# Products of a batch's last two key tiles issued after the next batch's first scores, and the maximum's turn one key projection earlier

**Profiler page.** The page is one execution under the profiler, slowest core; times in us unless marked ns, Lnnn a source line. Parts: engine busy times, 40 slices in busy tenths (PEclk is TensorE's granted clock), DMA queues, the critical chain, the costliest instruction groups (busy, mean ns, idle before and its releaser), DMA issues. The chain is left out here.

```text
span 1640.8 us, 54137 instructions
## 1 busy us (share of the span) xinstructions
PE 1545.2 (94%) x23612; PEld 1146.0 (70%) x23612; DVE 1047.4 (64%) x2140; ACT 964.9 (59%) x1713; POOL 282.1 (17%) x229
## 2 busy tenths in 40 slices
PE   5989999999999999999999999999997489999997
PEld 3557777776767777777776777777775378888886
DVE  5476666666666666666666666666667656666651
ACT  3456666666666666666666666666653345545442
POOL 4441111122211111112221111111100101111100
PEclk9989999999999999999999999999998789999998
DMA  6434444444444444444544444444331200000000
GB/s 204 141 112 120 117 115 120 113 109 141 108 105 105 118 117 115 118 112 112 137 113 105 105 115 116 116 118 118 70 88 37 77 1 7 7 7 7 7 7 13
DMA packets 84251, 150.70 MB, mean 92 GB/s; under 512 B 41744, under 2 KB 50208, under 8 KB 84016
## 3 DMA queue, kind: packets, MB, share of 16 engines
q1 hardware_dynamic: 82896, 146.65, 33.8%
q10 hardware_dynamic: 1120, 0.59, 0.1%
HBM read 64.29 MB, written 4.19 MB: 42 GB/s over the span
## 5 line engine op out<-in xcount | busy, mean ns | idle before, releaser
L782 DVE TENSOR_REDUCE mx<-ring 128x1 f32<-128x512 f32 x768 | 487.3, 683 | 229.8 <-PE ring L928 229.4
L735 ACT ACTIVATE PR<-sc 128x512 f32<-128x512 f32 (+1 forms) x832 | 451.1, 598 | 96.6 <-PE sc L956 92.5
L672 POOL TENSOR_TENSOR cTl<-ctx_w,cTh 128x1024 f16<-128x1024 f32 x120 | 198.8, 1656 | 872.5 <-ACT cTh L698 861.1
L956 PEld LDWEIGHTS sc<-QS,KS 128*128 128x128 f16 (+1 forms) x3328 | 217.7, 99 | 60.8 <-issue 2.3
L956 PE MATMUL sc<-QS,KS 128*128 128x128 f16 (+1 forms) x3328 | 256.1, 220 | 1.8 <-ACT PR L735 0.9
L972 PE MATMUL out_ps<-PR,V 128*32 128x64 f32 x13312 | 252.6, 222 | 4.6 <-issue 1.8
L193 DVE SCALAR_TENSOR_TENSOR Kl<-ring,bk_c,Kh 128x512 f16<-128x512 f32 x240 | 152.1, 634 | 159.5 <-ACT Kh L188 159.5
L928 PE MATMUL ring<-KS,QS 96*128 96x512 f16 x768 | 251.3, 383 | 2.7 <-DVE mx L782 2.7
L972 PEld LDWEIGHTS out_ps<-PR,V 128*32 128x32 f32 x13312 | 205.9, 110 | 64.9 <-ACT PR L735 34.6
L200 ACT COPY V<-ring 128x512 f32<-128x512 f32 (+1 forms) x217 | 120.4, 555 | 192.3 <-PE ring L181 192.3
L188 ACT ACTIVATE Kh<-ring,bk_c 128x512 f16<-128x512 f32 x240 | 143.0, 596 | 149.0 <-PE ring L166 143.7
(11 more groups left out here) (186 smaller groups left out, 1681.2 us busy)
## 6 DMA issues: line engine op xcount, KB each, us to landing
ctx_w<-in_ctx_T SPq DMA_DIRECT2D x32, 1601.0 KB, 7.6
KS<-Kh SPq DMA_DIRECT2D x512, 100.1 KB, 2.2
KS<-Kl SPq DMA_DIRECT2D x256, 100.1 KB, 2.2
QS<-q_rows SPq DMA_DIRECT2D x192, 16.0 KB, 1.9
xN<-in_x SPq DMA_DIRECT2D x4, 512.0 KB, 10.6
out_dram<-res SPq DMA_DIRECT2D x8, 256.0 KB, 2.1
q_rows<-qh SPq DMA_DIRECT2D x2, 512.0 KB, 2.6
q_rows<-ql SPq DMA_DIRECT2D x2, 512.0 KB, 3.1
```

The source lines that it names most:

```text
L672: pool.tensor_tensor(cTl[n % 2][:, :, w], ctxT[n % 2][:, :, w], cTh[n % 2][:, :, w], ALU.subtract).then_inc(ctx_split, 1)
L735: act.activation(PR[p_buf(b, t)][0:m, 512 * (j % 2):512 * (j % 2) + 512], sc[j % SC][0:m, :], ACT.Exp).then_inc(exped, 1)
L782: dve.tensor_reduce(mx[:, p, g:g + 1], bank[:, :], AX.X, ALU.max).then_inc(out_ring["B"], 1)
L956: last = pe.matmul(sc[j % SC][0:r, P * i:P * i + P], KS[b.par][:, p, P * t:P * t + r], QS[b.n % 3][:, p, :], start=True, stop=True)
```

**Timings so far.**

- median of 3 executions: 1640.05 us (1639.58 to 1641.42)
- the profiled execution: its time, its span: 1642.6 us, 1640.8 us
- TensorE matmuls busy: 1545.2 us, 94% of the span
- TensorE weight loads busy: 1146.0 us, 70%
- VectorE busy: 1047.4 us, 64%
- ScalarE busy: 964.9 us, 59%
- GpSimd busy: 282.1 us, 17%
- granted TensorE clock in the attention: 0.9 or more in nearly every slice

**Task.**

```python
q = _split_heads(Q @ W_Q + b_Q)          # 16 heads of 16; Q = layernorm(x), 32 x 64 x 256
k = _split_heads(K @ W_K + b_K)          # K = V = ctx_1024, 32 x 1601 x 256
v = _split_heads(V @ W_V + b_V)
scores = jnp.einsum('bhqd,bhkd->bhqk', q, k) * inv_sqrt_dk
weights = jax.nn.softmax(scores, axis=-1)
out = jnp.einsum('bhqk,bhkd->bhqd', weights, v)
return combined @ W_O + b_O
```

**Patch.** In `key_side_order` the turn M goes from behind the second of the last four key projections to behind the first of them. In `step` of TensorE the products of a batch's last two tiles leave the end of the step and are issued in the next step, right behind the scores of its first tile; those of the last batch follow after its step.

```diff
@@ key_side_order
-    return v[:early] + spread(others, maxima) + last[:2] + [("M",)] + last[2:]
+    return v[:early] + spread(others, maxima) + last[:1] + [("M",)] + last[1:]
@@ TensorE, step(prev, b, q, r)
                         scores(b, t)
+                        if t == 0 and prev is not None:
+                            for before in (KT - 2, KT - 1):
+                                products(prev, before)
                         uses = SLOTS[t] if q is not None else []
...
-                    for before in (KT - 2, KT - 1):
-                        products(b, before)
-
...
                 step(fixed(NB - 2), fixed(NB - 1), None, None)
+                for before in (KT - 2, KT - 1):
+                    products(fixed(NB - 1), before)
                 spread_totals(fixed(NB - 1), sc[0])
```

**Predicted.** TensorE was taken to bound the attention, its matmuls busy 37.01 of 37.4 us a batch. The sum was 1640 + 13 (boundaries) + 1 (last boundary) + 1 (turn) = 1655 us; predicted 1654 us, range 1645 to 1661.

**Effect.** Change in run time: +1.6%.

The changed kernel took 1667.26 us (median of 4, 1665.92 to 1669.03) against 1640.74 us for the kernel before (median of 4, 1639.58 to 1642.18): 26.5 us slower, a ratio of 1.0157 (95% interval 1.0140 to 1.0174).

The account below looks back on a forecast made before the run.

Parts of the forecast that it names:

- The mechanism that was priced: At each batch's end, the next scores wait on TensorE for tile 12's exponentials: 0.43 us later at each boundary.
- two terms of the sum: Of 1640 + 13 + 1 + 1: the 13 us for 31 batch boundaries and the 1 us for the turn.
- TensorE bounds the attention: In the attention, TensorE's matmuls are busy 37.01 of 37.4 us a batch; an earlier exponential alone gives nothing.
- The way to the other side: Next batch's exponentials start about 0.9 us earlier, bringing back more than 0.43 a batch: 1635 us; faster by over 0.2%: 0.08.
- each boundary costs 0.43 us: Between batches, scores and last two tiles' products end at 609.91, against 609.48 before; 31 boundaries, 13 us.
- second half of the scores: At the batch boundary, this half waits until 608.66, then takes 0.22 us (half of 0.45) before the products.
- The 1 us for the last boundary: At the last boundary, without key projections behind tile 12, the moved products cost more, about 1 us.
- The turn may cost 0.05 to 0.1 us a batch: At the moved turn, values are ready at 602.65, TensorE wants them at 602.64; 1 to 3 us in all.

Follow-up runs that it names:

- the pair with the wait covered: Kernel before with the last 512-column key projection behind tile 12's scores, 1625.80 us; the same with both tiles' products behind the next batch's first scores, 1631.50 us.

**Why the prediction was wrong.**

The direction was right and the size was not: 14 us more was forecast (1654, range 1645 to 1661), and 26.5 us more were measured (1667.26), outside the range. The mechanism that was priced, a wait uncovered at each batch's end, is the larger part of the slowdown, so the direction was not luck; two terms of the sum were too small, the turn's above all.

The main cause of the slowdown is TensorE's wait for the exponentials of a batch's last key tile, which the move of the products uncovers. The next batch's first scores write the two banks that those exponentials still read, and the products of tile 11, which used to fill that time, now stand behind them. TensorE's weight loads stood still for these exponentials 0.81 and 0.18 us a batch, where it had been 0.20 and 0.21. With the products moved alone the kernel took 1660.61 us (ratio 1.0112), and the attention's body (from the first batch's maximum to the last batch's, 1143.0 us before) grew by 16.8 us, of 26.3 for the whole change. With tile 11's products left ahead of the scores, so that they fill the wait again, 3.7 of the 16.8 were left. With a key projection of 1.3 us put into that time, the same move of both tiles' products cost 0.2 us in the body.

The rest, about 9 us, is the turn's move: alone it took the kernel to 1650.20 us (ratio 1.0047), 9.2 us in the body.

Point by point:

- "TensorE bounds the attention, so a hole costs its whole length, and an earlier exponential gives nothing." It held. The next batch's exponentials start 0.77 us earlier against the key projection (1.54 us behind it, where it was 2.31), and the rest of the batch took 28.16 us, before 28.15. The way to the other side that was named, that the earlier exponentials would bring more back than the wait costs (a time of 1635 us), found nothing.
- "The scores wait until the exponentials are done, and each boundary costs 0.43 us, 13 us in all, and 1 for the last." The mechanism was right and the size too low: 0.54 us in the timeline, 16.8 us in the 30 boundaries of the body. For the second half of the scores 0.22 us was taken, half of a score tile's loads; it took 0.33 from its first load to the products' first load (620.47 to 620.80), since the products' loads started 0.11 us after the scores' last load had ended. The rest agrees within 0.01 us: the second half started 1.45 us behind the start of the last key projection, as taken, and the products took 1.04 us, where 1.03 was taken. The 1 us for the last boundary isn't borne out: from the scores of tile 12 to those of the next batch's third tile it took 4.98 us before (1234.82 to 1239.80) and 5.11 after (1261.01 to 1266.12), 0.13 more. The two don't compare cleanly, as the stretch before holds a stop of 1.17 us in the loads of tile 11's products for which the profile names no semaphore.
- "The turn may cost 0.05 to 0.1 us a batch, 1 to 3 us in all." This is the step that failed most: moved alone, it cost 0.31 us a batch, 9.2 us in the body, where the sum had 1. Priced was only the wait for VectorE's value, and that part was right: with a value that was long there, the turn started 0.06 us earlier, and the body was 2.0 us shorter. Left out was the price of the place: what the turn's neighbours cost. Before, the turn stood between a key projection and products, and the trace shows it interleaved with these: the first products start at 604.25, ahead of the last of the turn's matmuls at 604.41. It and 64 products took 1.44 us together (604.02 to 605.46). Now the turn takes 0.54 between scores and a key projection (614.29 to 614.83), and the products 1.03 (616.23 to 617.26), 0.13 more; and a hole of 0.09 stands ahead of the turn even with no value to wait for (the turn starts 0.54 behind the scores, whose own length is 0.45, 602.19 to 602.64). The hole ahead of the products, now behind a key projection, is 0.09 (614.83 to 616.23 is 1.40, less a projection's 1.31), where the turn in that place had one of 0.07 (602.64 to 604.02 is 1.38, less 1.31). In sum 0.13 + 0.09 + 0.02, and 0.06 of wait, are the 0.30.

The Trainium skill, in "TensorE: Matmul & The Clock Gate", section "Step-by-step: what each phase is for", says that TensorE pulls weight loads ahead of running matmuls when they go to the background buffer or to other row groups, while matmuls keep their order. The trace agrees where scores follow a key projection: the load starts 0.21 us ahead of its matmul (618.36 and 618.57). It shows no such lead where products follow scores or a key projection (at 616.23 load and matmul start together), nor at the turn (with no value to wait for, both start at 605.90). That is where the holes stand; why these loads get no lead was not tested. On the order of the matmuls the trace of the kernel before doesn't agree: products that the program issues behind the turn start at 604.25, ahead of the last of the turn's matmuls at 604.41, and so in the other batches looked at (118.72 and 118.88, 641.60 and 641.76).

**What to carry to other kernels.**

When an instruction that waits is moved forward on a saturated engine, ask first what used to be done during that wait: it is that work, and not the moved instruction's own length, that sets the price. Moving work into the wait (a key projection behind the last scores, the products as before) gained 16.7 us where the products' move forward lost 19. And when pieces of work change neighbours on TensorE, take the price of each junction from a row with the same two neighbours; the length of a piece between other neighbours doesn't contain it.

**What the runs showed of the hardware that was not expected.**

- Junctions between kinds of matmuls cost about 0.1 us each, with no semaphore to wait for: 0.09 from scores to the turn, 0.09 from a key projection to the products, 0.11 from scores to the products. Behind the products there is one too, 0.09 us (their loads end at 617.17, and the next key projection starts at 617.26). From a key projection to scores there was none.
- The clock in the last batch is not the same in every execution. There VectorE prepares the feed-forward weights, and TensorE, without key projections, has holes. From the last maximum to the last totals the kernel with the products moved alone took 47.7 us at a mean granted clock of 0.79, and the changed kernel, with the turn moved too, 41.5 at 0.88; before it was 42.5 at 0.88. In the first, one stretch of 10 us had a granted clock of 0.50, that is 1.2 GHz and not 2.4, behind 10 us in which matmuls were in flight for 2.97:

```profile
1265.00:1275.00 10.00, 2.97 (x77) 2.11 (x78) 9.86 (x14) 2.64 (x6) 0.00 (x0) 0.83 0.00 0
1275.00:1285.00 10.00, 10.00 (x96) 7.00 (x95) 9.76 (x10) 1.08 (x2) 0.00 (x0) 0.50 0.01 2
```

  This is the windows view of the kernel with the products moved alone. The lower clock comes with 5.2 us more there, and with 6.9 us in the pair with the wait covered; this is more than the 2.2 and 5.5 us by which the medians of these two runs are above what their bodies give (19.0 less 16.8, and 5.7 less 0.2). Each rests on one profiled execution, in both cases the longest of its kernel's four, and what brings the lower clock about was not tested. It need not be the edit: nineteen executions of the kernel before, unchanged, ran from 1638.60 us (mean granted clock 0.982 over the whole) to 1644.77 (0.978). So a comparison of whole times carries a few us of this, which a comparison of the bodies leaves out.
